# Silu mixture: split fp32r down-projection, token weights spread by DMA, expert weights streamed in a ring

## What was changed

The down-projection takes the form of the up-projection: the weights, split into high and low fp32r parts, are stationary, and the activations, split by ScalarE (high part of chunks 0 and 1) and VectorE (the rest), move with 512 columns in three passes per chunk. Its result has channels on its partitions and tokens along the columns. So the weight of a token is no longer a scalar per partition: the weights are written to DRAM and read back spread over all partitions, VectorE adds the output bias and multiplies, GpSimd adds the experts up, and at the end of a trip TensorE turns the sum back with four transposes before it is added to x. The bias matmuls go. The buffer of activations before the split is single. The raw weights of an expert are loaded in a ring of three slots in each silu stage; three experts are split ahead of the first trip and the others during it. Next trip's weights are turned at step 6 and no longer at step 8. The gated stages' weights are given back before the silu stages, and band attention has buffers of its own where it used theirs. The diff, without the changes of names and of memory:

```diff
-                if call == 1 and 1 <= j <= 6:
-                    load_silu_weights(nc, sp, io, K.w1, K.s1.loaded, j - 1, 6)
+                if call == 1 and j == 1:
+                    load_silu_small(nc, sp, io, K.w1, K.s1.loaded)
+                    for e in range(SLOTS):
+                        load_silu_expert(sp, io, K.w1, K.s1.raw_full, e)
...
-def silu_stage(nc, K, call):
+def silu_stage(nc, K, call, io):
 
 
     CH = 4
+    FRONT, BACK = slice(0, 2), slice(2, 4)
     X, c, w, s, base = K.X, K.c, K.w1, K.s1, call * TRIPS
...
         r = route_buffers(sb, ps, 1)
+        a = sb("a", [P, CH, BLOCK])
+        a_hi, a_lo = ([sb(f"a_{n}{i}", [P, CH, BLOCK], F32R) for i in range(2)] for n in ("hi", "lo"))
+        weighted = [sb(f"weighted{i}", [P, BLOCK]) for i in range(2)]
+        acc = [sb(f"acc{i}", [P, BLOCK]) for i in range(2)]
+        w_hi, w_lo = (sb(f"w_{n}", [P, NE, 2, 512], F32R) for n in ("hi", "lo"))
         x_hi, x_lo = ([sb(f"x_{n}{i}", [P, BLOCK], F32R) for i in range(2)] for n in ("hi", "lo"))
+        cw_wide = [sb(f"cw_wide{i}", [P, E, BLOCK]) for i in range(2)]
+        cw_rows = nc.dram_tensor(f"s{call}_cw_rows", [2, E, BLOCK], F32, kind="Internal").ap()
         route = Route(nc, 1, X, r, s, c, w)
         block = ctx.enter_context(nc.Block())
+        EARLY = 3
 
         def before(j, p, e):
             return (j, p, e - 1) if e else (j - 1, 1 - p, NE - 1)
...
                 n = base + j
                 step = at(n, NE, e)
                 b = (p + e) % 2
+                x = ORDER[e]
                 wait(pe, s.y_done, step - 1)
                 for k in range(CH):
-                    pe.wait_ge(s.a_ready[k], step + 1)
-                    for t in range(GROUP):
-                        last = nc.tensor.matmul(buf.ps_y[b][:, t * D:(t + 1) * D], buf.a[b][:, k, t * P:(t + 1) * P],
-                                                w.we2[:, ORDER[e], k, :], start=(k == 0 and t == 0),
-                                                stop=(e > 0 and k == CH - 1), skip_group_check=True)
-                if e == 0:
-                    pe.wait_ge(s.cwT_ready, n + 1)
-                    for t in range(GROUP):
-                        last = nc.tensor.matmul(buf.ps_y[b][:, t * D:(t + 1) * D], r.cwT[p][:, t * P:(t + 1) * P], w.be2[:, :],
-                                                start=False, stop=True, skip_group_check=True)
+                    if k == 0:
+                        pe.wait_ge(s.low_front, step + 1)
+                    if k == 2:
+                        pe.wait_ge(s.low_back, step + 1)
+                    nc.tensor.matmul(ps_y[b][:, :], w_hi[:, x, 1, k * D:(k + 1) * D], a_hi[b][:, k, :], start=(k == 0), stop=False)
+                    nc.tensor.matmul(ps_y[b][:, :], w_hi[:, x, 1, k * D:(k + 1) * D], a_lo[b][:, k, :], start=False, stop=False)
+                    last = nc.tensor.matmul(ps_y[b][:, :], w_lo[:, x, 1, k * D:(k + 1) * D], a_hi[b][:, k, :], start=False, stop=(k == CH - 1))
                 last.then_inc(s.y_full, 1)
+
+            def turn_sum(j, p):
+                n = base + j
+                pe.wait_ge(s.acc_ready, at(n, E, E))
+                wait(pe, s.cwT_ready, n + 1 if isinstance(j, int) and j == TRIPS - 1 else n + 2)
+                for t in range(GROUP):
+                    last = nc.tensor.transpose(r.ps_l[:, t * P:(t + 1) * P], acc[p][:, t * P:(t + 1) * P], c.ident[:, :])
+                last.then_inc(s.turned, 1)
 
...
                 more = not (isinstance(j, int) and j == TRIPS - 1)
+                first = isinstance(j, int) and j == 0
                 pe.wait_ge(s.x_parts, n + 1)
                 for e in range(NE):
                     step = at(n, NE, e)
-                    if isinstance(j, int) and j == 0:
+                    x = ORDER[e]
+                    if first:
                         pe.wait_ge(s.w_parts, at(call, NE, e + 1))
...
                         chunk = slice(k * P, (k + 1) * P)
...
+                    if not first and e == 2:
+                        turn_sum(j - 1, 1 - p)
                     if more and e == 2:
...
                     if more and e == 4:
+                        wait(pe, s.x_done, n)
                         route.pe_logits(pe, j + 1, n + 1, 1 - p)
-                    if more and e == 8:
+                    if more and e == 6:
                         route.pe_cwT(pe, j + 1, n + 1, 1 - p)
...
             route.pe_hidden(pe, 0, base, 0)
+            wait(pe, s.x_done, base)
             route.pe_logits(pe, 0, base, 0)
...
             outputs(TRIPS - 1, 1, NE - 1)
+            turn_sum(TRIPS - 1, 1)
+
+        @block.sync
+        def _(sp):
+            for j in range(TRIPS):
+                n, p = base + j, j % 2
+                sp.wait_ge(s.cwT_ready, n + 1)
+                sp.dma_start(cw_rows[p], r.cwT[p][0:E, :]).then_inc(s.cw_stored, 16)
+                sp.wait_ge(s.cw_stored, 16 * (n + 1))
+                if j:
+                    sp.wait_ge(s.y_done, at(n - 1, NE, 2 + E // 2))
+                half = E // 2
+                sp.dma_start(cw_wide[p][:, 0:half, :], cw_rows[p, 0:half, :].partition_broadcast(P)).then_inc(s.cw_wide_early, 16)
+                sp.dma_start(cw_wide[p][:, half:E, :], cw_rows[p, half:E, :].partition_broadcast(P)).then_inc(s.cw_wide_late, 16)
+                if j == 0:
+                    for e in range(SLOTS, NE):
+                        sp.wait_ge(s.w_parts, at(call, NE, e - SLOTS + 1))
+                        load_silu_expert(sp, io, w, s.raw_full, e)
 
         @block.scalar
         def _(act):
...
                 wait(act, s.y_full, at(n - 1, NE, -1))
                 nc.scalar.copy(x_hi[p][:, :], r.ps_x[:, :]).then_inc(s.x_high, 1)
 
-            for e in range(NE):
-                nc.scalar.copy(w_hi[:, ORDER[e], :], w.we1[:, ORDER[e], :]).then_inc(s.w_high, 1)
+            def weights_high(e):
+                act.wait_ge(s.raw_full[e % SLOTS], raw_loads(call, e))
+                nc.scalar.copy(w_hi[:, ORDER[e], :, :], w.raw[e % SLOTS][:, :, :]).then_inc(s.w_high, 1)
 
             def trip(j, p):
                 n = base + j
...
                 for e in range(NE):
                     step = at(n, NE, e)
                     b = (p + e) % 2
-                    wait(act, s.y_full, step - 1)
                     for k in range(CH):
                         act.wait_ge(s.h_full[k], step + 1)
-                        nc.scalar.activation(buf.a[b][:, k, :], buf.ps_h[k][:, :], ACT.Silu,
-                                             bias=w.be1[:, ORDER[e], k:k + 1]).then_inc(s.a_ready[k], 1)
+                        if k == 0:
+                            wait(act, s.low_front, step)
+                        if k == 2:
+                            wait(act, s.low_back, step)
+                        nc.scalar.activation(a[:, k, :], ps_h[k][:, :], ACT.Silu, bias=w.be1[:, ORDER[e], k:k + 1]).then_inc(s.a_ready[k], 1)
+                        if k == 1:
+                            act.wait_ge(s.a_ready[1], step + 1)
+                            wait(act, s.y_full, step - 1)
+                            nc.scalar.copy(a_hi[b][:, FRONT, :], a[:, FRONT, :]).then_inc(s.high_front, 1)
+                    if isinstance(j, int) and j == 0 and e + EARLY < NE:
+                        weights_high(e + EARLY)
                     if more and e == 2:
                         route.act_xnT(act, j + 1, n + 1, 1 - p)
                         x_high(n + 1, 1 - p)
...
                     if more and e == 5:
                         route.act_exp(act, j + 1, n + 1, 1 - p)
                         route.act_pair(act, j + 1, n + 1, 1 - p)
-                    if more and e == 8:
+                    if more and e == 6:
                         route.act_cwT(act, j + 1, n + 1, 1 - p)
 
+            for e in range(EARLY):
+                weights_high(e)
             route.act_xnT(act, 0, base, 0)
             x_high(base, 0)
             route.act_hidden(act, 0, base, 0)
...
 
         @block.gpsimd
         def _(pool):
-            def trip(j, p):
-                n = base + j
-                route.pool_rstd(pool, j, n, p)
+            def x_low(n, p):
                 pool.wait_ge(s.x_high, n + 1)
                 nc.gpsimd.tensor_tensor(x_lo[p][:, :], r.xnT[p][:, :], x_hi[p][:, :].bitcast(F32), ALU.subtract).then_inc(s.x_parts, 1)
 
-            in_trips(pool, trip)
-
-        @block.vector
-        def _(dve):
+            def add_expert(j, p, e):
+                n = base + j
+                if e == 0:
+                    return
+                pool.wait_ge(s.y_done, at(n, NE, e + 1))
+                wait(pool, s.acc_ready, at(n, E, e - 1))
+                nc.gpsimd.tensor_tensor(acc[p][:, :], acc[p][:, :], weighted[e % 2][:, :], ALU.add).then_inc(s.acc_ready, 1)
+
             def trip(j, p):
...
                     if not (isinstance(j, int) and j == 0 and e == 0):
-                        jj, pp, ee = before(j, p, e)
```

(172 more changed lines are left out.)

## The program it belongs to

```python
logits = jax.nn.relu(xf @ Wr1 + br1) @ Wr2 + br2
gates = jax.nn.softmax(logits, axis=-1)
tg, ti = jax.lax.top_k(gates, K)          # K = 2
tg = jax.nn.softmax(tg / K, axis=-1)
out = jax.nn.silu(xf @ Ws1 + bs1) @ Ws2 + bs2
for e in range(E):
    h = jax.nn.silu(xf @ We1[e] + be1[e]) @ We2[e] + be2[e]
    w = jnp.sum(tg * (ti == e), axis=-1)
    out = out + w[:, None] * h
...
x = x + 0.5 * _L1_ffn_ref(_layernorm(x, axis=-1), ...)
```

## Where the time went without the edit

| | us |
|---|---|
| time, median of 3 runs | 3764.39 (3757.08 to 3764.49) |
| the profiled execution: its time, and its span | 3761.55, 3759.8 |
| PE busy in the span | 2976.9 (79%) |
| DVE busy | 2419.8 (64%) |
| ACT busy | 1712.8 (46%) |
| POOL busy | 826.0 (22%) |
| line 590, the down-projection's matmuls, busy | 537.2 |
| line 302, VectorE's weighted sum, busy | 144.2 |

### One profiled run, no edit

The page is one execution under the profiler, slowest core; times in us unless marked ns, Lnnn a source line. Parts: engine busy times, 40 slices in busy tenths (PEclk is TensorE's granted clock), DMA queues, the critical chain, the costliest instruction groups (busy, mean ns, idle before and its releaser), DMA issues. The chain is left out here.

```text
span 3759.8 us, 83932 instructions
## 1 busy us (share of the span) xinstructions
PE 2976.9 (79%) x33754; PEld 2399.7 (64%) x33754; DVE 2419.8 (64%) x5095; ACT 1712.8 (46%) x2463; POOL 826.0 (22%) x596
## 2 busy tenths in 40 slices
PE   6998777777777776998899998755666555699998
PEld 5877666656665665777798988532322233598887
DVE  6998787878778876888622222477999777322221
ACT  3554333333333332545444443226888555344443
POOL 1221444444344442222100000171000221000000
PEclk8999899998899997999899999575555677799999
DMA  3111000000000000221000000000000000000001
GB/s 100 46 50 65 2 3 2 3 3 2 3 3 3 3 3 2 77 76 57 23 1 1 0 0 9 2 0 0 1 0 0 1 1 0 1 1 1 1 1 23
DMA packets 35587, 53.45 MB, mean 14 GB/s; under 512 B 10618, under 2 KB 29780, under 8 KB 31060
## 3 DMA queue, kind: packets, MB, share of 16 engines
q1 hardware_dynamic: 32754, 48.91, 3.9%
q10 hardware_dynamic: 2530, 0.03, 0.0%
HBM read 46.57 MB, written 2.36 MB: 13 GB/s over the span
## 5 line engine op out<-in xcount | busy, mean ns | idle before, releaser
L590 PEld LDWEIGHTS s_ps_y<-w_we,s_a 128*128 128x128 f32 x4608 | 536.3, 192 | 11.2
L590 PE MATMUL s_ps_y<-w_we,s_a 128*128 128x128 f32 x4608 | 537.2, 275 | 0.0
L650 ACT ACTIVATE s_a<-s_ps_h,w_be 128x512 f32<-128x512 f32 x576 | 383.9, 690 | 334.3 <-PE s_ps_h L613 332.5
L302 DVE SCALAR_TENSOR_TENSOR s_acc<-s_ps_y,s_cw,s_acc 128x128 f32<-128x128 f32 x512 | 144.2, 344 | 588.6 <-PE s_ps_y L590 588.6
L1710 DVE CUSTOM_DVE_ANT_0 be_logs<-be_joint,be_logs 128x1024 f32<-128x1024 f32 x256 | 293.3, 1220 | 7.6 <-ACT be_logs L1683 7.6
L1683 ACT ACTIVATE be_logs<-be_joint,b_tiny 128x1024 f32<-128x1024 f32 x256 | 281.5, 1119 | 9.6 <-PE be_joint L1653 3.4
L1653 PE MATMUL be_joint<-be_partsT_k,be_partsT_q 64*128 64x512 f32 x512 | 194.8, 765 | 94.1 <-DVE be_sums L1710 90.6
L611 PE MATMUL s_ps_h<-s_x_hi,s_w_hi 128*128 128x512 f32 x576 | 240.0, 417 | 3.9 <-issue 3.9
L612 PE MATMUL s_ps_h<-s_x_lo,s_w_hi 128*128 128x512 f32 x576 | 227.7, 395 | 0.0
L613 PE MATMUL s_ps_h<-s_x_hi,s_w_lo 128*128 128x512 f32 x576 | 227.2, 395 | 0.0
L1653 PEld LDWEIGHTS be_joint<-be_partsT_k,be_partsT_q 64*128 64x128 f32 x512 | 71.9, 277 | 215.9 <-DVE be_sums L1710 211.5
(11 more groups left out here) (343 smaller groups left out, 6901.9 us busy)
## 6 DMA issues: line engine op xcount, KB each, us to landing
g_cw_wide<-g_cw_rows SPq DMA_DIRECT2D x32, 1024.0 KB, 5.7
ld_natural<-L_ffn_w SPq DMA_DIRECT2D x2, 1024.0 KB
X<-L_attn_x SPq DMA_DIRECT2D x4, 512.0 KB, 9.7
w_we<-L_ffn_We SPq DMA_DIRECT2D x8, 256.0 KB
w_we<-L_ffn_We SPq DMA_DIRECT2D x1, 2048.0 KB
out<-X SPq DMA_DIRECT2D x4, 512.0 KB, 7.3
m_w_qkv<-L_attn_w_qkv SPq DMA_DIRECT2D x1, 1536.0 KB, 6.2
ld_natural<-L_ffn_w SPq DMA_DIRECT2D x1, 512.0 KB
```

Of the source, the lines that this page charges most:

```text
L302: last = nc.vector.scalar_tensor_tensor(out=buf.acc[:, t, :], in0=buf.ps_y[b][:, t * D:(t + 1) * D], scalar=r.cw[p][:, t, ORDER[e]:ORDER[e ...
L590: last = nc.tensor.matmul(buf.ps_y[b][:, t * D:(t + 1) * D], buf.a[b][:, k, t * P:(t + 1) * P], w.we2[:, ORDER[e], k, :], start=(k == 0 an ...
L650: nc.scalar.activation(buf.a[b][:, k, :], buf.ps_h[k][:, :], ACT.Silu, bias=w.be1[:, ORDER[e], k:k + 1]).then_inc(s.a_ready[k], 1)
```

## Measured

New time over old: 0.974, so faster.

The changed kernel takes 3664.5 us (median of 4 runs, 3658.12 to 3673.5) against 3762.32 us before (4 runs); the ratio is 0.974, 95% interval 0.9726 to 0.9755. The profiled execution took 3673.5 us, with a span of 3671.6 us; the one before had a span of 3759.8 us.

The account below looks back on a forecast made before the run. TensorE was taken to bound both silu stages: 16 x 7.5 = 120 us saved by it alone, about 5 us a trip or 80 us after stalls, tails and fills about even. Predicted 3685 us, range 3635 to 3740.

Parts of the forecast that it names:

- its opponents: Silu stages: VectorE's added work, sharing with GpSimd and routing waits; at worst a trip of about 63 us, 3790 us; slower 0.06.
- the routing's exchange: Silu trips: exchange between VectorE and ScalarE, with the first trip's weight splitting, stalls TensorE about 2.5 us a trip.
- TensorE's term: Silu down-projection: twelve passes replace 32 half passes, 0.7 to 0.8 us off a step; TensorE alone about 54 us a trip.
- VectorE's load: Silu steps: subtractions, copy and combination, 4.0 to 4.4 us plus 0.3 for sharing; with routing 48 to 51 us a trip.
- little slack: Silu trips: VectorE at 48 to 51 us, just below TensorE's about 54 us.
- Tails and fills about even out: Tails and fills: claimed to about cancel, beside 80 us saved in all by the trips.
- 80 us from the trips: Both silu stages: about 5 us left a trip after stalls, 80 us in all.
- The forecast's 0.3 us a step for sharing: Silu steps: VectorE operations run longer beside GpSimd's, so 0.3 us added to VectorE's 4.0 to 4.4 us.

## Looking back

### Why the prediction was right, and what was mis-sized

The main cause of the 98 us is the shorter down-projection on TensorE: twelve fp32r passes of 512 columns at 0.227 us in place of 32 fp32 half passes of 128 columns at 0.11 us. A step (one expert, four tiles) fell from 6.31 to 5.44 us and a trip (nine steps) from 61.4 to 54.76 us, sixteen times. The predicted mechanism, its place and its opponents were right; three sizes were off (TensorE's gain, the routing's exchange and the start of a stage), in ways that partly cancelled. The Trainium skill, page FP8 and Floating Point Precision, section TensorE Precision Notes, says that true fp32 takes four passes through the array; the traces agree, since an fp32 matmul of 512 columns took two times 0.43 us, 3.8 times the 0.227 us of an fp32r pass. Three passes for four is the gain.

- **That the split and not the turn brings it.** Putting the weights stationary and moving 512 columns, but in plain fp32 and without the split, gave 3733 us, 27 us under the kernel before. Those come from the bias matmuls that went and 0.14 us a step, 2.1 us a trip in all, less a start of each stage that was 5 to 6 us longer. The split brings the other 69 us.
- **TensorE's term** was forecast as 0.7 to 0.8 us a step and 7.5 us a trip. It is 0.87 us a step. The reading of 2.82 us for twelve passes held a slow first pass after the fp32 ones; among their own kind twelve take 2.72 us. From the plain-fp32 run to the changed kernel, nine steps save 9 x 0.73 = 6.6 us, on top of 2.1, so that TensorE alone would gain 8.7 us a trip.
- **VectorE's load** was forecast as 4.3 to 4.7 us a step and 48 to 51 us a trip, just under TensorE. Its step is 4.25 us. That it stays below was tested: with its second subtraction cut to one column the trip fell by 0.67 us, and with a third of the down-projection's passes left out, 8.2 us of TensorE's work in a trip, it fell by 3.6 us, to 51.17 us, with VectorE busy for 92% of the time. So the "little slack" is real: 3.6 us, where the forecast's own figures (54 us for TensorE, 48 to 51 for VectorE) had 3 to 6.
- **The routing's exchange** (ScalarE and VectorE rank the experts for the next trip in turns) was forecast at 2.5 us a trip, a size that no row gave, so that its nearness is luck. TensorE's 8.7 us less the trip's 6.65 leave 2.05 us. The trace of the changed kernel shows where, at step 5 of every trip: ScalarE changes to the table of Exp, then stands 4.03 us until VectorE, which first splits and combines its own step, has ranked the experts, and changes back.

```profile
2112.49 1.28 ACT L210 ACT_TABLE_LOAD   x1
...
2118.05 0.20 ACT L258 ACTIVATE s_small<-s_small 128x4 f32<-128x4 f32 x1 [4.03 <-DVE s_small L239]
2118.28 1.28 ACT L669 ACT_TABLE_LOAD   x1
```

TensorE stands behind it, for the weights of the tokens from VectorE and for ScalarE's activations:

```profile
2116.14 0.39 PE L578 MATMUL s_ps_y<-s_a_hi,s_w_hi 128*128 128x512 f32 x1
...
2119.58 0.60 PE L282 MATMUL s_route_ps_l<-ident,s_cw 128*9 128x128 f32 x4 [0.57 <-DVE s_cw L276]
...
2122.55 0.50 PE L604 MATMUL s_ps_h<-s_x_hi,s_w_hi 128*128 128x512 f32 x1 [0.59 <-ACT s_a L669]
...
2124.05 0.39 PE L578 MATMUL s_ps_y<-s_a_hi,s_w_hi 128*128 128x512 f32 x1
```

This step takes 2124.05 - 2116.14 = 7.91 us. In plain fp32 the same step took 6.63 us beside 6.17 for its neighbours, 0.46 us more; by that, 5.90 us would be expected here, so about 2.0 us are the exchange's. ScalarE's stand is not the split's doing alone: in plain fp32, where VectorE splits nothing, ScalarE stood 4.96 us at this place, and TensorE, with its longer step, lost nothing by it.

```profile
2062.67 0.21 ACT L258 ACTIVATE s_small<-s_small 128x4 f32<-128x4 f32 x1 [4.96 <-DVE s_small L239]
```

What runs show is a part: with VectorE's second subtraction cut to one column ScalarE's stand fell to 3.36 us and this step to 7.24, which is the 0.67 us that the trip gained. With the third of the passes left out, where a step is shorter still, TensorE stood 3.20 us here. On what the other 1.3 us hang is not shown: no run took the exchange away, and none put the turn of the next trip's token weights back from step 6 to step 8, where the change had moved it from.

- **"Tails and fills about even out"** failed. A stage's first result came 7.5 us later than before (36.8 us after the stage's first operation against 29.3, and 35.6 against 28.1), because the fourth expert's weights queue behind the 2 MB spread of token weights. With these loads issued first, the delay fell to 30.8 and 30.5 us and the kernel took 3654.5 us; where the other 1.5 and 2.4 us come from is not shown.

The sum: in a stage, seven trips save 45.6 us (6.65 each, and 1 us less in all, since the first two take 55.2 and 55.4 us), and the last one with its tail 6.3 us; the fill takes back 7.5: 44.4 us. The first stage fell by 44.3 us (508.9 to 464.6), the second by 50.3, since two of its trips had taken 63.9 and 65.2 us in the profiled execution before. Forecast were 80 us from the trips and nothing for the fills; it was 104 us and 15 lost. The two errors partly hid each other, and that the time came within 20 us of the forecast is in part luck. What the medians' 98 us hold beyond these 89 us no run shows in full; the two long trips before are 6 of them if they are usual.

### What to carry to other kernels

Where TensorE is bound by fp32, three fp32r passes of split operands beat fp32 by a fifth (2.72 us for 3.45 a step). Widening the moving operand alone gave 0.14 us of a 6.31 us step, since an fp32 half pass took 0.43 us for 512 columns and 0.11 us for 128. Price the split on the engine that does it, per step: here VectorE's 4.25 us fitted into a step of 5.44 us. Then look for the serial exchanges between other engines that fitted into the longer step: the routing's cost TensorE nothing in steps of 6.17 us and about 2 us a trip in steps of 5.44, of which 0.67 us went with one of VectorE's subtractions. Request a ring of weights ahead of any bulk transfer that the first trip does not need yet: 6.0 us of the first stage and 5.1 us of the second hung on the order in which DMAs were issued.

### What the runs showed of the hardware

Where VectorE and GpSimd both read from the SBUF (the on-chip memory), they took turns, and did not slow each other gradually. GpSimd's additions in the changed kernel (start us, us), and VectorE's split in the same stretch:

```profile
2125.89 2.29 POOL L709 TENSOR_TENSOR s_acc<-s_acc,s_weighted 128x512 f32<-128x512 f32 x1 [9.31 <-DVE s_weighted L756]
...
2135.56 1.29 POOL L709 TENSOR_TENSOR s_acc<-s_acc,s_weighted 128x512 f32<-128x512 f32 x1 [2.64 <-DVE s_weighted L756]
```

```profile
2125.80 1.23 DVE L737 TENSOR_TENSOR s_a_lo<-s_a,s_a_hi 128x1024 fp32r<-128x1024 f32 x1
2126.96 1.76 DVE L739 CAST s_a_hi<-s_a 128x1024 fp32r<-128x1024 f32 x1
...
2135.76 2.17 DVE L737 TENSOR_TENSOR s_a_lo<-s_a,s_a_hi 128x1024 fp32r<-128x1024 f32 x1 [0.36 <-ACT s_a_hi L673]
2137.86 0.68 DVE L739 CAST s_a_hi<-s_a 128x1024 fp32r<-128x1024 f32 x1
```

GpSimd's addition took 1.29 us where it came first, and 2.29 us where VectorE's subtraction had started 0.09 us ahead of it: about its own time plus a wait of 1 us. The other way round, the subtraction that started 0.20 us behind the 1.29 us addition took 2.17 us and not 1.23. VectorE's copy took 0.68 us with no addition beside it, and 1.76 us behind the longer addition: it ends 0.54 us after that addition, so it had waited for it. The Trainium skill, page SBUF — State Buffer, section Who interferes with whom, says that VectorE and GpSimd share one pair of ports under an exclusive lock, which is held for the whole instruction while the other is blocked; the rows agree. The forecast's 0.3 us a step for sharing was about right in the mean (the copy's mean is 0.92 us, 0.24 above 0.68, and the first subtraction's 1.34, 0.11 above 1.23). With the third pass of the down-projection left out, where VectorE is the next bound, such a wait lies in its step:

```profile
2112.80 1.22 DVE L736 TENSOR_TENSOR s_a_lo<-s_a,s_a_hi 128x1024 fp32r<-128x1024 f32 x1
2113.93 1.79 DVE L738 CAST s_a_hi<-s_a 128x1024 fp32r<-128x1024 f32 x1
...
2117.56 1.22 DVE L736 TENSOR_TENSOR s_a_lo<-s_a,s_a_hi 128x1024 fp32r<-128x1024 f32 x1
```

The copy took 1.79 us, and VectorE's step 2117.56 - 2112.80 = 4.76 us.
